# Decoder layer on one core: queries and keys projected turned, two batches at a time, and scores on four row groups of 32

## The chip, the cores and the metric

One NeuronCore of a Trainium2 chip runs the whole program in one launch. It has a matrix engine (TensorE, PE in the profile; its weight loads are listed apart as PEld), three engines for elementwise work (VectorE = DVE, ScalarE = ACT, GpSimd = POOL) and a queue that issues transfers (SyncE = SP). The metric is the device time of one execution in microseconds (us). Three runs of the kernel before took 973.57, 978.23 and 980.93 us; the median is 978.23.

## The reference

A decoder layer over 32 batches of 128 rows of 128 numbers. Causal self-attention has 16 heads of 64, of which the first 32 are turned by rope (halves of 16); cross-attention has 16 query heads of 8 on 4 heads of keys and values; a routed feed-forward of 8 experts, two for each row, closes the layer.

```python
qkv = einsum('bsm,qhdm->bqhsd', x, W_qkv)                 # 16 heads of 64
qk  = qkv[:, :2, ..., :32];  qk = qk * cos + rotate_half(qk) * sin
attn = softmax(where(causal, -inf, Q @ K.T) / sqrt(64))
x = layernorm(x + concat(attn @ V) @ W_o.T)
x = layernorm(x + cross_attention(x, context, masks))     # rope on its 8 dims too
gates = sinkhorn((x @ router_w.T + b) / temp); top two of eight
x = layernorm(x + (x + sum over two experts of gate * (relu(x@wg) * (x@wp)) @ wo))
```

## The kernel before, in words

The program has an attention phase and a feed-forward phase. The attention phase is a software pipeline of 35 slots. Slot s works on four batches at once, one in each stage: **f** (batch s: x transposed, projected to Q, K and V, rope, Q and K transposed), **k** (batch s-1: self-attention), **a** (batch s-2: first layernorm, first half of cross-attention) and **c** (batch s-3: second half of cross-attention, second layernorm, router logits). A slot is full, with all four stages, from s=3 to s=31. From slot 23 on the routing of the first 20 batches is put in pieces into the slots.

Nothing schedules at run time: the work of each engine in a slot is one list written out by hand (`slot` in each engine's block), and every engine walks its own list in order. An instruction that waits holds up everything behind it on its engine. Seven PSUM banks of 512 columns are shared by name: `SlotRing` gives each product a bank (f.Q0 to f.Q5 are the six projections, k.S0 to k.S3 the scores of four heads each, k.PT the turned probabilities, c.PT those of cross-attention, and so on) and counts fillings and drainings. PE may fill a bank only when its last user has been read out (`free`), and readers wait for `filled`.

What the steps below speak of:

- `x_transpose` (transposes are L760) turns x of one batch; ACT copies the result as `xT_hi`, DVE subtracts to get `xT_lo` (L618). `qkv(n)` (L788 to L790) makes 512 columns of Q, K or V with three f32r matmuls, x stationary and the weights moving, rows of the sequence on the partitions.
- Rope of 8 heads at a time: ACT copies the bank to `qk` (`q_copy`); POOL `rope_sin` makes two 128x128 products (L394), DVE `rope_cos` one of 128x256 (L593), POOL `rope_add` adds them (L400). `qk_transpose(n)` then turns four blocks (L760, the rows named `ident,qk`), and ACT and DVE copy them out as `qT`, `kT`.
- `scores(u)` does 8 heads: two causal masks added by a bf16 matmul (L809), then 8 f32 matmuls, each on 64 of the 128 rows of the array (L814); an f32 matmul is two instructions in the trace. Softmax of a fill of four heads: DVE `scores_max` (L584), four exponentials with row sums on ACT (L465), DVE `recip_fill` (L589), POOL `norm_fill` (L385), PE `prob_transpose` (L760, `ident,prob`), a copy, then `pv` and `out_proj` (L844).
- Of the other stages: `xqkv` (L857), `xpv` (L889), `xscores` (L873), the two layernorms (`normalise`, L613) and the transposes of cross-attention's probabilities (L760, `ident,xprob`), which open a slot on PE.

The feed-forward phase walks 78 blocks of 128 gathered rows, with up to `AHEAD` blocks loaded in advance, and ends with the last layernorm.

## Time and profile before

| | before |
|---|---|
| median of three runs | 978.23 us |
| profiled execution | 974.22 us |
| its span | 972.4 us |
| PE busy | 872.7 us (90%) |
| DVE / ACT / POOL busy | 724.4 / 701.1 / 557.3 us |
| first full slot of the loop (s=4) opens | 82.10 us |
| the last slot with stage f (s=31) closes | 734.90 us |
| attention phase ends | 784.8 us |

The profiled execution is one run of the program; its span is the time between its first and last instruction, and 1.8 us lie around it. A timeline row gives a start, a duration, the engine, the source line, what goes out of what, the tile and the count of instructions put together; in square brackets stands how long the engine was idle before, and which instruction of another engine released it. The rows of TensorE overlap at their ends, since its matmuls are pipelined.

### The profile page before, as it was taken

The page shows a single profiled execution, that of the slowest core. Times are in us where ns is not written, and L with a number is a line of the kernel's source. Part 1 is how long each engine was busy: PE and PEld are TensorE (multiplying, and loading weights), DVE is VectorE, ACT ScalarE, POOL GpSimd, SP SyncE. Part 2 cuts the span into 40 slices and gives each one's busy share as a digit, 9 for nine tenths or more (in the row PEclk, how much of TensorE's full clock was granted, in tenths as well). Part 3 has the DMA queues.
Part 4 walks back from the last instruction along what each step waited for, and adds up shares of the span by engine and source line. Part 5 has one row for each costly group of instructions (what it writes and reads, how often), then busy time and mean ns, then how long its engine had stood idle before and what let it go on. Part 6 is the DMA issues. An engine that isn't in the chain of part 4 may idle for free. (4 is left out here: it accounts for less than half of the span.)

```text
span 972.4 us, 23084 instructions
## 1 busy us (share of the span) xinstructions
PE 872.7 (90%) x6694; PEld 676.5 (70%) x6694; DVE 724.4 (74%) x2124; ACT 701.1 (72%) x2471; POOL 557.3 (57%) x846
## 2 busy tenths in 40 slices
PE   4999999999999999999999897799998769998970
PEld 3777777777777777777777765577776447776760
DVE  3678888878888888888888878888887546754773
ACT  3788888888888888888888876588788335454553
POOL 5665555555555555555555665488886215577760
PEclk9999999999999999999999999899999669999995
DMA  4990000000000000000000000010000141114344
GB/s 129 260 105 11 10 8 8 8 8 11 8 8 8 11 10 8 8 8 8 8 10 10 8 9 10 9 31 26 24 24 23 37 120 34 37 55 140 117 119 121
DMA packets 63300, 39.17 MB, mean 40 GB/s; under 512 B 15905, under 2 KB 60193, under 8 KB 63233
## 3 DMA queue, kind: packets, MB, share of 16 engines
q1 hardware_dynamic: 58688, 28.89, 13.2%
q0 software_dynamic: 4544, 9.45, 2.9%
q8 instruction: 35, 0.57, 0.2%
q14 instruction: 33, 0.26, 0.1%
HBM read 21.51 MB, written 16.81 MB: 39 GB/s over the span
## 5 line engine op out<-in xcount | busy, mean ns | idle before, releaser
L465 ACT ACTIVATE prob<-ps,negmax 128x128 f32<-128x128 f32 x512 | 181.2, 412 | 9.8 <-DVE negmax L584 9.8
L385 POOL TENSOR_TENSOR prob<-prob,recip 128x512 f32<-128x512 f32 x128 | 136.8, 1078 | 42.7 <-DVE recip L589 42.6
L473 ACT ACTIVATE xprob<-ps,xmax 128x128 f32<-128x128 f32 x512 | 144.9, 420 | 20.4 <-DVE xmax L584 20.4
L394 POOL TENSOR_TENSOR qk_sin<-qk,sin_sb 128x128 f32<-128x128 f32 x256 | 115.3, 470 | 57.3 <-ACT qk L452 57.0
L465 ACT ACTIVATION_READ_ACCUMULATOR prob<-ps,negmax 128x1 f32 x512 | 129.4, 253 | 0.0
L584 DVE TENSOR_REDUCE xmax<-ps 128x4 f32<-128x512 f32 x128 | 87.2, 688 | 33.4 <-PE ps L873 33.1
L1506 POOL DMA_INDIRECT answered<-ysb,goes_to x78 | 77.0, 987 | 57.1 <-DVE ysb L1597 41.2
L452 ACT ACTIVATE qk<-ps 128x512 f32<-128x512 f32 x128 | 74.0, 604 | 48.8 <-PE ps L790 48.8
L400 POOL TENSOR_TENSOR qk<-qk_cos,qk_sin 128x256 f32<-128x256 f32 x128 | 94.5, 739 | 20.4 <-DVE qk_cos L593 20.4
L409 POOL TENSOR_TENSOR ve<-mv,eps 128x1 f32<-128x1 f32 x64 | 12.1, 189 | 159.6 <-DVE mv L607 159.2
L788 PE MATMUL ps<-w_lo,xT_hi 128*128 128x512 f32 x192 | 91.8, 478 | 7.4 <-DVE xT_lo L618 7.4
L584 DVE TENSOR_REDUCE negmax<-ps 128x4 f32<-128x512 f32 x128 | 84.9, 685 | 16.1 <-PE ps L814 16.1
L760 PE MATMUL ps<-ident,prob 128*128 128x128 f32 x512 | 78.9, 277 | 11.1 <-POOL prob L385 9.8
L814 PEld LDWEIGHTS ps<-kT,qT 64*128 64x128 f32 x1024 | 62.8, 189 | 27.9 <-issue 27.9
L760 PEld LDWEIGHTS ps<-ident,prob 128*128 128x128 f32 x512 | 60.0, 141 | 25.2 <-POOL prob L385 9.7
L790 PE MATMUL ps<-w_hi,xT_hi 128*128 128x512 f32 x192 | 77.5, 404 | 0.0
L789 PE MATMUL ps<-w_hi,xT_lo 128*128 128x512 f32 x192 | 77.4, 403 | 0.0
L760 PE MATMUL ps<-ident,qk 128*128 128x128 f32 x512 | 74.4, 278 | 2.7 <-POOL qk L400 2.7
L814 PE MATMUL ps<-kT,qT 64*128 64x128 f32 x1024 | 75.1, 286 | 0.0
L1347 POOL DMA_INDIRECT placed<-x_all,place x64 | 63.4, 991 | 18.3 <-issue 17.4
L760 PE MATMUL ps<-ident,xprob 128*128 128x128 f32 x512 | 72.6, 280 | 0.0
L834 PE MATMUL ps<-probT,v 128*64 128x128 f32 x1024 | 70.9, 281 | 0.0
(211 smaller groups left out, 2246.0 us busy)
## 6 DMA issues: line engine op xcount, KB each, us to landing
xg<-placed SPq DMA_DIRECT2D x8, 528.0 KB, 7.0
yq<-answered SPq DMA_DIRECT2D x8, 512.0 KB
placed<-blank_x SPq DMA_DIRECT2D x1, 3008.0 KB, 25.4
xf<-in_x SPq DMA_DIRECT2D x32, 64.0 KB, 1.9
xres<-in_x SPq DMA_DIRECT2D x32, 64.0 KB
cx<-in_ctx SPq DMA_DIRECT2D x32, 64.0 KB, 1.8
out_y<-yo SPq DMA_DIRECT2D x8, 256.0 KB, 2.4
placed<-blank_x SPq DMA_DIRECT2D x1, 1984.0 KB, 23.8
```

Source lines behind the costliest of these rows:

```text
L385: nc.gpsimd.tensor_tensor(prob[:, n], prob[:, n], recip[:, n, :, None].broadcast_to([128, 4, S]), ALU.mult).then_inc(normed, 1)
L394: last = nc.gpsimd.tensor_tensor(sines[:, :, side, :], part[:, :, 1 - side, :], table, ALU.mult)
L400: nc.gpsimd.tensor_tensor(qk[:, 8 * n:8 * n + 8, 0:ROPE], qk_cos[:, 8 * n:8 * n + 8, :], qk_sin[:, 8 * n:8 * n + 8, :], ALU.add).then_inc( ...
L465: last = nc.scalar.activation(prob[:, n, j, :], bank(name)[:, j * S:(j + 1) * S], ACT.Exp, bias=negmax[:, n, j:j + 1], accum_out=sums[:, n ...
L473: last = nc.scalar.activation(xprob[:, n, g, :], bank(name)[:, g * S:(g + 1) * S], ACT.Exp, bias=xmax[:, n, g:g + 1])
L584: nc.vector.tensor_reduce(dst, bank(name).rearrange("p (j s) -> p j s", j=4), AX_X, ALU.max, negate=True).then_inc(done, 1)
L760: return nc.tensor.transpose(dst, src, ident[:])
L788: nc.tensor.matmul(dst, xT_hi[:], w_lo[:, cols], start=True, stop=False)
L789: nc.tensor.matmul(dst, xT_lo[:], w_hi[:, cols], start=False, stop=False)
L790: done(f"f.Q{n}", nc.tensor.matmul(dst, xT_hi[:], w_hi[:, cols], start=False, stop=True))
L814: last = nc.tensor.matmul(dst[r][:, j * S:(j + 1) * S], qT[q][rows, 4 * u + j, :], kT[q][rows, 4 * u + j, :], start=False, stop=(j == 3), ...
L1506: nc.gpsimd.indirect_dma_start(answered[g], bass.IndirectOffsetOnAxis(goes_to[g][:, j:j + 1], 0), ysb[:, i, :], None, bounds_check=plan.si ...
```

## The change

Queries and keys are computed turned. In an even slot x of two batches is transposed (`f.XT0`, `f.XT1`, both in bank 2). The weights are now stationary, and x of the two batches moves past them, 256 columns at a time: Q of both batches in the even slot, K of both in the odd slot, 24 f32r matmuls in each. The weights are put in an order in which a rope pair's halves lie in the same partitions of neighbouring blocks, so that the result is in the layout that the scores read; `qk_transpose`, its 16 transposes a slot and the four copies behind them are gone. Rope runs on these blocks over all 64 dims, with tables that hold 1 and 0 where nothing is turned: `rope_cos`, `rope_sin` and `rope_add` are one pass of 128x512 each, four of each in a slot, through two buffers (`raw`, `crossed`). V of a batch is made a slot later (stage v, `values(0)`, `values(1)`, the old form), so the pipeline has five stages and 36 slots, and the loop turns over four slots.

`scores()` does all 16 heads at once, in four banks: four masks, then 32 matmuls on 32 rows each, four neighbours on four row groups. `normalise` of the first layernorm writes one copy instead of two. The lists of all engines are written in a new order and the banks given out anew. At the start the weights come in thirds, and PE turns the rope tables before they are used; some blank tiles moved into `xprobT`, which the first slot of stage c waits for; `AHEAD` is 3 instead of 7; routing starts at slot 24.

```diff
-STAGE = {"f": 0, "k": 1, "a": 2, "c": 3}
+EVEN = ("f.XT0", "f.XT1")
+STAGE = {"f": 0, "v": 1, "k": 2, "a": 3, "c": 4}
...
-            "c.PT0": 0, "f.XT": 4, "c.PT1": 3, "c.PT2": 6, "k.S0": 1, "k.S1": 2, "f.Q0": 6, "a.T": 0, "c.PT3": 4, "f.Q1": 5,
...
+            "c.PT0": 6, "c.PT1": 1, "c.PT2": 4, "k.S0": 1, "k.S1": 0, "k.S2": 6, "k.S3": 3, "f.XT0": 2, "f.XT1": 2, "c.PT3": 5,
...
             def rope_sin(s, n):
                 drained(pool, s, f"f.Q{n}")
-                for side in range(2):
-                    table = sin_sb[:, None, side * ROPE // 2:(side + 1) * ROPE // 2].broadcast_to([128, 8, ROPE // 2])
-                    last = nc.gpsimd.tensor_tensor(sines[:, :, side, :], part[:, :, 1 - side, :], table, ALU.mult)
-                last.then_inc(sin_done, 1)
+                wait(pool, roped, 4 * s + n - 1)
+                nc.gpsimd.tensor_tensor(crossed[n % 2][:], raw[n % 2][:, ::-1], sinT[:, :, None, :].broadcast_to([128, 2, 2, S]),
+                                        ALU.mult).then_inc(sin_done, 1)
...
+            def q_copy(s, r, n):
+                wait(act, cos_done, 4 * s + n - 1)
+                wait(act, sin_done, 4 * s + n - 1)
+                copy(s, f"f.Q{n}", raw[n % 2][:].rearrange("p a b s -> p (a b s)"), 1.0 if r % 2 else DK ** -0.5)
...
                 def x_transpose():
-                    pe.wait_ge(xf_loaded[p], loads(f, p))
-                    done("f.XT", transpose(free("f.XT")[:, 0:S], xf[p][:]))
+                    for i in range(2):
+                        pe.wait_ge(xf_loaded[i], loads(f, 0))
+                        done(f"f.XT{i}", transpose(free(f"f.XT{i}")[:, 0:S], xf[i][:]))
...
+                    hi, lo = xT_hi[r // 2], xT_lo[r // 2]
+                    for ab in range(2):
+                        at = (8 * p + 2 * n + ab) * S
+                        part = dst[:, 2 * ab * S:2 * (ab + 1) * S]
+                        nc.tensor.matmul(part, w_lo[:, at:at + S], hi[:], start=True, stop=False)
+                        nc.tensor.matmul(part, w_hi[:, at:at + S], lo[:], start=False, stop=False)
+                        last = nc.tensor.matmul(part, w_hi[:, at:at + S], hi[:], start=False, stop=True)
+                    done(f"f.Q{n}", last)
...
-                def scores(u):
+                def scores():
...
+                    pe.wait_ge(roped, 4 * (s - p))
...
+                    for g in range(4):
+                        for ab in range(2):
+                            for n in range(4):
+                                rows = slice(32 * n, 32 * n + 32)
+                                last = nc.tensor.matmul(dst[n][:, g * S:(g + 1) * S], qR[pair][rows, g, ab, p, :], kR[rows, g, ab, p, :],
+                                                        start=False, stop=(g == 3 and ab == 1), skip_group_check=True)
```

The first place is PE's queue from the scores on. In the kernel before, between the second piece of the scores and the first turning of probabilities, it reads (names as in the code; a name after `waits` is what the instruction waits for):

```order
L809 MATMUL ps<-causal,identb 128x512 [waits bank_drained0,bank_drained3]
L809 MATMUL ps<-causal,identb 128x512
L814 MATMUL ps<-kT,qT 128x128 x8
L857 MATMUL ps<-xwq_sb,xcT 128x128 [waits bank_drained4,bank_drained0]
L858 MATMUL ps<-xwkv_sb,xcT 128x64
L760 MATMUL ps<-ident,prob 128x128 [waits bank_drained6,normed]
L760 MATMUL ps<-ident,prob 128x128 x3
L788 MATMUL ps<-w_lo,xT_hi 128x512 [waits bank_drained1]
```

and in the changed kernel, in an even slot, from the wait for the scores' operands on (the REGISTER_ALU and ISA rows carry waits alone; the transposes for cross-attention and the first projections follow):

```order
L74 REGISTER_ALU [waits roped]
L74 ISA [waits bank_drained6,bank_drained0,bank_drained1]
L872 MATMUL ps<-causal,identb 128x512 [waits bank_drained3]
L872 MATMUL ps<-causal,identb 128x512 x3
L878 MATMUL ps<-kR,qR 128x128 x32
L833 ISA
L74 REGISTER_ALU [waits xf_loaded0]
L817 MATMUL ps<-ident,xf 128x128 [waits bank_drained2]
L74 REGISTER_ALU [waits xf_loaded1]
L817 MATMUL ps<-ident,xf 128x128 [waits bank_drained2]
L817 MATMUL ps<-ident,xprob 128x128 [waits bank_drained5,bank_drained2]
L817 MATMUL ps<-ident,xprob 128x128 x3
```

All scores now stand in one piece ahead of everything else of the slot but cross-attention's transposes, and the two transposes of x (`ident,xf`) are in the same bank, the second behind the draining of the first.

The second place is POOL, from the start of rope and softmax in a slot. Before, from the first rope product to the third normalisation:

```order
L394 TENSOR_TENSOR qk_sin<-qk,sin_sb 128x8x16 x2
L384 ISA
L385 TENSOR_TENSOR prob<-prob,recip 128x512
L398 ISA
L400 TENSOR_TENSOR qk<-qk_cos,qk_sin 128x8x32
L311 ISA
L394 TENSOR_TENSOR qk_sin<-qk,sin_sb 128x8x16 x2
L384 REGISTER_ALU
L385 TENSOR_TENSOR prob<-prob,recip 128x512
L405 TENSOR_TENSOR xr<-xt 128x160
L384 REGISTER_ALU
L385 TENSOR_TENSOR prob<-prob,recip 128x512
```

and in the changed kernel, from the first normalisation to the second rope product, behind which the third normalisation stands:

```order
L418 TENSOR_TENSOR prob<-prob,recip 128x512
L345 ISA
L74 ISA
L424 TENSOR_TENSOR crossed<-raw,sinT 128x512
L429 REGISTER_ALU
L431 TENSOR_TENSOR qR<-qR,crossed 128x512
L417 REGISTER_ALU
L418 TENSOR_TENSOR prob<-prob,recip 128x512
L435 TENSOR_TENSOR xr<-xt 128x160
L345 REGISTER_ALU
L424 TENSOR_TENSOR crossed<-raw,sinT 128x512
```

The first rope product has moved behind the first normalisation; between the first and the second there are still a product and a sum, both now 512 elements a partition, and one more product stands between the second and the third.

The third place is DVE from the first maximum of the scores to the first reciprocal. Before:

```order
L584 TENSOR_REDUCE negmax<-ps 128x4
L307 REGISTER_ALU
L560 COPY xcT<-ps 128x256
L307 REGISTER_ALU
L584 TENSOR_REDUCE negmax<-ps 128x4
L311 REGISTER_ALU
L593 TENSOR_TENSOR qk_cos<-qk,cos_sb 128x256
L307 ISA
L560 COPY xprobT<-ps 128x512
L589 RECIPROCAL recip<-sums 128x4
```

and in the changed kernel, in an even slot, right behind the first two maxima:

```order
L673 TENSOR_TENSOR xT_lo<-ps,xT_hi 128x128
L672 REGISTER_ALU
L673 TENSOR_TENSOR xT_lo<-ps,xT_hi 128x128
L341 ISA
L598 COPY xcT<-ps 128x256
L635 TENSOR_REDUCE negmax<-ps 128x4
L341 REGISTER_ALU
L635 TENSOR_REDUCE negmax<-ps 128x4
L341 REGISTER_ALU
L598 COPY xprobT<-ps 128x512
L640 RECIPROCAL recip<-sums 128x4
```

All four maxima now stand ahead of the first reciprocal, and in an even slot the two subtractions for x as well; rope's first pass over cosines, which stood ahead of it, follows it now.

## Rows read from the trace of the kernel before

**Rows 1.** busy time of each engine by stretch: us, busy us (instructions), clock, DMA share, GB/s

```profile
82.10:307.25 225.15, 220.76 (x1843) 173.37 (x1842) 183.91 (x511) 186.66 (x672) 124.64 (x210) 1.00 0.03 9
...
734.90:754.30 19.40, 16.75 (x152) 12.39 (x151) 14.56 (x44) 15.22 (x62) 12.33 (x16) 1.00 0.07 22
754.30:784.80 30.50, 19.76 (x85) 12.23 (x83) 14.90 (x47) 8.91 (x29) 7.58 (x12) 0.58 0.10 29
```

**Rows 2.** TensorE in time order, one slot: start us, us, engine, line, tiles, count, idle

```profile
312.48 0.60 PE L809 MATMUL ps<-causal,identb 128*128 128x512 bf16 x2
313.02 1.16 PE L814 MATMUL ps<-kT,qT 64*128 64x128 f32 x16
314.11 0.49 PE L857 MATMUL ps<-xwq_sb,xcT 128*128 128x128 f32 x2
...
315.08 0.65 PE L760 MATMUL ps<-ident,prob 128*128 128x128 f32 x4 [0.31 <-POOL prob L385]
...
318.15 0.40 PE L788 MATMUL ps<-w_lo,xT_hi 128*128 128x512 f32 x1
318.38 0.39 PE L789 MATMUL ps<-w_hi,xT_lo 128*128 128x512 f32 x1
...
326.32 1.09 PE L760 MATMUL ps<-ident,qk 128*128 128x128 f32 x8
327.17 0.71 PE L873 MATMUL ps<-xkT,xqT 128*128 128x512 f32 x2
...
327.83 1.95 PE L844 MATMUL ps<-wo_sb,oT 128*128 128x128 f32 x16
...
329.76 0.64 PE L760 MATMUL ps<-ident,xprob 128*128 128x128 f32 x4
```

**Rows 3.** TensorE in a narrow window: the first four instructions of line 889

```profile
316.35 0.64 PE L889 MATMUL ps<-xprobT,xv 128*32 128x512 f32 x4
```

**Rows 4.** VectorE in time order, the same slot and the start of the next

```profile
311.53 0.42 DVE L560 COPY xcT<-ps 128x256 f32<-128x256 f32 x1 [0.40 <-PE ps L760]
...
313.67 0.16 DVE L589 RECIPROCAL recip<-sums 128x4 f32<-128x4 f32 x1
314.21 1.29 DVE L584 TENSOR_REDUCE negmax<-ps 128x4 f32<-128x512 f32 x2 [0.38 <-PE ps L814]
...
324.73 1.36 DVE L584 TENSOR_REDUCE xmax<-ps 128x4 f32<-128x512 f32 x2 [0.61 <-PE ps L873]
...
326.61 0.34 DVE L613 TENSOR_SCALAR x<-y,mv,rstd 128x128 f32<-128x128 f32 x1
...
331.03 0.69 DVE L560 COPY xprobT<-ps 128x512 f32<-128x512 f32 x1
```

**Rows 5.** costliest groups: line engine op, out<-in xcount | busy, mean ns | idle before

```profile
L465 ACT ACTIVATE prob<-ps,negmax 128x128 f32<-128x128 f32 x512 | 181.2, 412 | 9.8 <-DVE negmax L584 9.8
```

**Rows 6.** GpSimd in time order, the same slot

```profile
313.91 1.04 POOL L385 TENSOR_TENSOR prob<-prob,recip 128x512 f32<-128x512 f32 x1 [1.04 <-DVE recip L589]
314.91 0.72 POOL L400 TENSOR_TENSOR qk<-qk_cos,qk_sin 128x256 f32<-128x256 f32 x1
...
316.43 1.22 POOL L385 TENSOR_TENSOR prob<-prob,recip 128x512 f32<-128x512 f32 x1
317.61 0.53 POOL L405 TENSOR_TENSOR xr<-xt 128x160 f32<-128x160 f32 x1
```

**Rows 7.** all engines in time order, the first slot

```profile
9.21 3.46 POOL L379 TENSOR_TENSOR w_lo<-prob,w_hi 128x1536 fp32r<-128x1536 f32 x1 [5.03 <-ACT w_hi L457]
...
12.96 0.18 DVE L570 CAST qm_all<-qm_u 128x32 f32<-128x32 uint8 x1 [3.35 <-DMA eidx_sb<-in_eidx]
```

**Rows 8.** TensorE in time order, first scores and first full slot

```profile
22.71 0.59 PE L809 MATMUL ps<-causal,identb 128*128 128x512 bf16 x2 [0.50 <-ACT kT L452]
...
82.10 0.64 PE L760 MATMUL ps<-ident,xprob 128*128 128x128 f32 x4
```

**Rows 9.** the tile blank_ends: duration ns min/median/max, first and last start us

```profile
L342 SPq DMA_DIRECT2D placed<-blank_ends x2: 7992/10269/12546, 31.7 to 53.8; - x2
```

More of the change, by code:

```diff
@@ L29 @@
 SINKHORN_ITERS = 3
-AHEAD = 7
+AHEAD = 3
 class SlotRing:
@@ L224, in attention_phase @@
         w_hi_ready = sem("w_hi_ready")
-        w_lo_ready = [sem(f"w_lo_ready{half}") for half in range(2)]
+        w_lo_ready = [sem(f"w_lo_ready{third}") for third in range(3)]
         xf_loaded = [sem(f"xf_loaded{p}") for p in range(2)]
@@ new lines, in values @@
+                def values(n):
+                    if isinstance(s, int) and s == 1 and n == 0:
+                        pe.wait_ge(w_lo_ready[2], 1)
+                    dst = free(f"v.V{n}")
+                    pair, rows = (r - 1) % 4 // 2, slice((1 - p) * S, (2 - p) * S)
+                    cols = slice((4 + n) * COLS, (5 + n) * COLS)
+                    nc.tensor.matmul(dst, xT_hi[pair][:, rows], w_lo[:, cols], start=True, stop=False)
+                    nc.tensor.matmul(dst, xT_lo[pair][:, rows], w_hi[:, cols], start=False, stop=False)
+                    done(f"v.V{n}", nc.tensor.matmul(dst, xT_hi[pair][:, rows], w_hi[:, cols], start=False, stop=True))
@@ L929, in slot @@
                 if on(k):
-                    scores(0)
-                if on(f):
-                    qkv(0)
+                    scores()
+                if on(f) and p == 0:
+                    x_transpose()
+                if isinstance(s, int) and s == 0:
+                    pe.wait_ge(pads_made, 2)
+                    for i in range(2):
+                        last = transpose(ps[:, 7, i * S:(i + 1) * S], turning[i].rearrange("p h a i -> p (h a i)"))
+                    last.then_inc(tables_turned, 1)
+                if on(c):
+                    xprob_transpose(3)
                 if on(a):
                     xc_transpose()
-                if on(c):
-                    xprob_transpose(3)
                 if on(f):
-                    qkv(1)
-                if on(k):
-                    scores(1)
+                    qk(0)
+                    qk(1)
                 if on(a):
```

422 lines of the change are left out of this document (218 added, 204 removed), and 6 rows, old and new, of the table ring.

## The prediction

> **What bounds it now.** I read the slices of the page first, then the busy time by stretch, then one slot engine by engine. PE is busy in nine tenths of almost every slice, and the stretch table says it closer: ten full slots take 225.15 us, 22.5 each, of which PE works 220.76, or 22.1 each; DVE and ACT work 18.4 and 18.7, POOL 12.5, at the full clock [rows 1]. So before, the full slots are bound by TensorE, and the waits of the slot's chains (scores, maximum, exponential, reciprocal, normalisation, transposes, values) lie under its work: the longest wait before a probability transpose that my slot shows is 0.31 us [rows 2]. Where stage f is missing this turns round: the next slot has a fifth less to do on PE (16.75 us) and still takes 19.40 [rows 1]. That is what a slot of these chains costs when nothing fills their waits, and the reader should keep it in mind, because the change takes work from PE and adds work to the chains.
>
> **What PE saves.** The 16 transposes go: eight start 0.85 us before the next row, 0.106 each [rows 2], so 1.7 a slot. The scores take two pieces of 1.63 now (0.54 for two masks, 1.09 to the next row) [rows 2]. After: four masks, 1.0; then 32 matmuls, 64 instructions. Sixteen instructions on two row groups take about 0.9, 0.112 a pair, and 16 on all rows (1.93 to the next row) 0.12 each [rows 2], so a pair runs together; four that hold separate parts of the array start together too [rows 3]. I take 0.112 for a quartet: 16 x 0.112 = 1.79, and 2.9 for all, 0.3 less than 3.26. The projections: 24 instructions of 256 columns for 12 of 512. The 512 columns have 0.40 in their row but the next follows at 0.23 [rows 2]; half of it is 0.115, close to the 0.112 of a short f32 one, and so the sum stays. If each took 0.23 whole, 2.8 more, of which 2.1 fall into the waits below and 0.7 show. PE's work is then 22.1 - 1.7 - 0.3 = 20.1 a slot.
>
> **What waits.** I walked the new lists in order, with the durations of the rows. First an odd slot; t=0 is the first transpose of cross-attention's probabilities.
> The scores need four banks at once, one of them that of c.PT0. Before, this copy starts 1.27 after those transposes do and takes 0.69 [rows 2, 4], so the scores start at 1.96 instead of 1.31 (+0.65), and the last quartet is at T = 4.75.
> DVE takes its first maximum 0.3 after that [rows 2, 4]. Ahead of the first reciprocal now lie two maxima (1.29), the copy a.T (0.42), two maxima (1.29) and a copy (0.69) [rows 4]: 3.69, less the overlap of about 0.05 that neighbours have, and the reciprocal is at T+3.7. The four exponentials of the first fill (4 x 0.41 [rows 5], from T+0.9 on) are done a microsecond earlier; DVE's order costs the time, not ACT. From the reciprocal to the normalisation 0.24, from there to the transposes 1.17 [rows 2, 4, 6]: PE may turn the first probabilities at T+5.1 = 9.85. It comes there at 8.05 (a transpose group of 0.64, two transposes, two projections of which the second waits for bank 2, and 0.49 [rows 2]). Wait: 1.8. Before, the second piece of the scores and a projection lay in this gap.
> POOL sets the next two. A rope pass of 512 elements is not in the trace; the nearest are 0.72 for 256 elements and 1.04 to 1.22 for the normalisation, the same shape and kind [rows 6]. I take 1.0; the bounds are 0.72 and 1.22. Between the first and second normalisation stand a product and a sum: the second probabilities come three passes after the first, at 12.85, where PE has about 2.3 of work (transposes, values, L889): wait 0.7. The third come after xr (0.53 in its row, 0.49 without the overlap [rows 6]), a product and a normalisation, at 15.3, against 1.7 of work: wait 0.8.
> Then PE has work up to the turning of x2 at 22.0, whose chain is now later: c.Y, moments, a rope pass that stands ahead of two maxima of 1.36, and a normalise of 0.34 [rows 4] bring it to 23.0: wait 1.0. The last is out_proj (1.95) [rows 2]. Slot: 20.1 + 0.65 + 1.8 + 0.7 + 0.8 + 1.0 = 25.0 us.
> In an even slot the second transpose of x needs bank 2 drained of the first, which DVE does behind two maxima: T + 0.3 + 1.3 + 0.25 instead of T + 0.2, so 1.65 later; the transposes for a.T, which DVE's next maxima stand behind, move with it, and the slot is 26.7.
> DVE, ACT and POOL stay below these slots: POOL's rope is eight passes of 1.0 where it was four sums of 0.72 and eight short products, about 15 in all of 25.
>
> **The sum.** From the profiled execution, 974.2 us (the median of the runs shown, 978.2, is 0.4% above it).
> Start. Constants are loaded at 12.96 in the first slot [rows 7]; the rope tables, written out, turned on PE and copied back, end some 1.7 later, ACT's splits of the last weights, behind the first Q copy, at about 19 (an estimate), and POOL's third of w_lo, which stands ahead of its first rope pass, takes 3.46 x 2/3 = 2.3 [rows 7], to 21.4. Then come 16 rope passes in a row, 16 us, before the scores of slot 2 can start: 37.4, where before they start at 22.71 [rows 8]. With slots 2, 3 and 4 at 20, 22 and 26.7 (the no-f slot's 19.40 and up) s=5 opens at 106.0, where s=4 opened at 82.10 [rows 8]: +23.9.
> Middle. Before, s=4 to s=31 take 652.8 us [rows 1, 8], 28 x 22.5 and 22.4 for routing. After, 27 slots remain: 14 x 25.0 + 13 x 26.7 = 697, and 15 of the routing's 22 (some falls into the waits): 712, +59.2.
> Tail. The three slots without f take 19.4 + 30.5 = 49.9 [rows 1]. There are four now, by their kind 22.7 (with V's projection of 1.4), 21 (19.4 and the later bank, x2's wait), and the same 30.5: 74.2, +24.3. The feed-forward phase starts with three blocks loaded instead of seven: +0.5.
> 974.2 + 23.9 + 59.2 + 24.3 + 0.5 = **1082 us**, 11% slower. What costs nothing: the wait for `cleared` in slot 4, whose transfers were issued between 31.7 and 53.8 us [rows 9] and are asked for at 79.5 (late, they would cost once what is missing); and ACT's two copies less, since ACT does not bind.
>
> **Rivals.**
> Half of the waits (0.18). Speaks for it: a rope pass may be nearer 0.72, and neighbours on POOL overlap. At 0.72 the odd slot loses 0.8 of waiting, and if x of the second batch does not wait, the even one 1.65 more: 24.3 on average, 1.5 less x 27 = 40, and 5 at the start (16 x 0.28): 1037.
> TensorE stays the bound (0.18; the other side). It decides if the first probabilities come by T+3.3, when PE gets there, and not at T+5.1, and the next two within 4.0 of it instead of 5.5. Then the slot is PE's 20.1 and today's 0.4: 20.5 x 27 + 22.4 = 576, -77; with a start of +18 and a tail of +21, 937. Against it: the no-f slot, which waits with less in its chains. Even is at a slot of about 21.9; I give 0.14 to faster and 0.04 to within 1%.
> The quartets do not start together (0.06). Then each of the 64 instructions takes the 0.056 at which 16 follow each other [rows 2]: 3.58 instead of 1.79, all of it on the way to the first maximum, +1.8 x 27 = +48: 1130. Against it: the four of [rows 3].
> The Trainium skill, "TensorE: Matmul & The Clock Gate", section "Wait — 56ns, not 53.3ns?", speaks for it: where matmuls are decoded by the sequencer's own program, each costs some 62 ns, and this binds when the array's work is shorter. By that, an estimate is 64 x 0.062 = 4.0 us, 2.2 more a slot. The trace does not agree as far as [rows 3] goes, four starts in one row of 0.64.
>
> **The numbers.** The forecast has 0.58; 1082, by itself 1055 to 1120 (POOL's pass between 0.9 and 1.2, the projections at 0.115 or 0.23 each: +0.7 x 27 = 19). The range goes from 1005, which leaves out the rival of the other side, to 1135, which takes in the last. One per cent is about what a measurement of this kernel can tell from no change: faster 0.14, same 0.04, slower 0.82.
>
> **What would show it.** In the profile after: slots of about 25.0 and 26.7 in turn, PE busy four fifths of a full slot; some 3.3 us of waiting a slot ahead of the transposes of `prob`, released by POOL, 1.0 ahead of the transpose of x2, released by DVE, and in even slots 1.6 ahead of the second transpose of x; 64 score instructions in 1.8 us; projections at 0.115 each; the first scores near 37. It would be wrong if PE's idle time ahead of `prob` stays under 1 us a slot, or if POOL's passes take 0.7 and less, or if the slots hold a wait that this walk does not have: a bank's, or ACT's.

## The result

The changed kernel takes 1226.64 us (median of ten runs, 1222.62 to 1234.34), the kernel before, on the same chips, 975.37 us (ten runs): 1.258 times as long (95% interval 1.254 to 1.262). The direction was forecast, the size was not: 1226.6 lies outside the range of 1005 to 1135 and 145 above the 1082. The profiled execution took 1228.4 us (span 1226.6), and it is the one that the rows below are from.

Busy time by stretch of the kernel after (us, then busy us with instructions of PE, PEld, DVE, ACT, POOL, then the granted clock, DMA share, GB/s): 27 full slots, the tail without stage f, an even and an odd slot, and one in which the loop jumps back:

```profile
125.50:964.80 839.30, 629.87 (x5742) 487.10 (x5741) 601.18 (x1357) 498.44 (x1782) 511.09 (x485) 0.91 0.03 9
964.80:1039.40 74.60, 53.52 (x453) 35.73 (x451) 43.37 (x131) 39.64 (x148) 33.55 (x44) 0.87 0.07 23
403.80:434.70 30.90, 21.84 (x215) 16.90 (x214) 22.11 (x49) 17.71 (x64) 17.77 (x17) 0.98 0.04 10
434.70:463.20 28.50, 23.22 (x215) 18.06 (x213) 21.25 (x47) 18.02 (x65) 17.75 (x17) 0.88 0.02 6
337.10:374.20 37.10, 27.32 (x215) 21.45 (x215) 22.15 (x49) 19.30 (x69) 17.76 (x17) 0.82 0.03 10
```

A full slot was bound by PE, 22.1 of 22.5 us at clock 1.00 [rows 1]. Now PE works 21.8 of 30.9 and 23.2 of 28.5, and no other engine is full either: DVE 22.1 and 21.3, POOL 17.8. PE's work did fall (in an odd slot of an experiment below, at clock 1.00, it is 20.1); what is lost is waiting, and rows of PE that run at a lower clock. The odd slot, in PE's order:

```profile
437.03 1.03 PE L872 MATMUL ps<-causal,identb 128*128 128x512 bf16 x4 [0.68 <-DVE xprobT L598]
437.99 2.07 PE L878 MATMUL ps<-kR,qR 32*128 32x128 f32 x64
...
445.18 0.65 PE L817 MATMUL ps<-ident,prob 128*128 128x128 f32 x4 [2.06 <-POOL prob L418]
...
446.73 1.94 PE L952 MATMUL ps<-xprobT,xv 128*32 128x512 f32 x8
449.21 1.11 PE L817 MATMUL ps<-ident,prob 128*128 128x128 f32 x4 [0.54 <-POOL prob L418]
...
452.24 0.93 PE L817 MATMUL ps<-ident,prob 128*128 128x128 f32 x4
...
461.11 0.33 PE L817 MATMUL ps<-ident,x 128*128 128x128 f32 x1 [1.84 <-DVE x_all L667]
```

The waits in square brackets stand where [rows 2] has 0.31 or none: ahead of the scores 0.68, of the probabilities 2.06 and 0.54, of x2 1.84. The 64 score instructions do take 2.07 us. `xpv` (L952 here, L889 before) takes 1.94 in this slot and 1.06 in the even slot before it. The page's groups say which instructions grew (busy us, mean ns, idle before them):

```profile
L418 POOL TENSOR_TENSOR prob<-prob,recip 128x512 f32<-128x512 f32 x128 | 156.5, 1232 | 224.2 <-DVE recip L640 224.1
...
L424 POOL TENSOR_TENSOR crossed<-raw,sinT 128x512 f32<-128x512 f32 x128 | 178.5, 1394 | 0.0
...
L431 POOL TENSOR_TENSOR qR<-qR,crossed 128x512 f32<-128x512 f32 x64 | 83.3, 1302 | 5.5 <-DVE qR L647 1.8
...
L647 DVE TENSOR_TENSOR qR<-raw,cosT 128x512 f32<-128x512 f32 x64 | 76.2, 1192 | 6.5 <-ACT raw L483 6.4
```

A rope pass on GpSimd takes 1.29 to 1.39 us on average, the normalisation 1.23, and the cosine product on DVE 1.11 to 1.19. In the slot above the same instructions read, on GpSimd:

```profile
443.65 1.40 POOL L418 TENSOR_TENSOR prob<-prob,recip 128x512 f32<-128x512 f32 x1 [6.58 <-DVE recip L640]
445.01 1.27 POOL L424 TENSOR_TENSOR crossed<-raw,sinT 128x512 f32<-128x512 f32 x1
446.36 1.27 POOL L431 TENSOR_TENSOR kR<-kR,crossed 128x512 f32<-128x512 f32 x1
447.59 1.49 POOL L418 TENSOR_TENSOR prob<-prob,recip 128x512 f32<-128x512 f32 x1
...
450.76 2.11 POOL L418 TENSOR_TENSOR prob<-prob,recip 128x512 f32<-128x512 f32 x2
...
455.88 1.27 POOL L431 TENSOR_TENSOR kR<-kR,crossed 128x512 f32<-128x512 f32 x1
...
457.84 0.55 POOL L441 TENSOR_TENSOR rstd<-ve,mhalf 128x1 f32<-128x1 f32 x1
```

and on VectorE:

```profile
443.49 0.66 DVE L647 TENSOR_TENSOR kR<-raw,cosT 128x512 f32<-128x512 f32 x1
...
446.47 1.70 DVE L647 TENSOR_TENSOR kR<-raw,cosT 128x512 f32<-128x512 f32 x1
```

One instruction has two durations. The cosine product takes 0.66 at 443.49, where GpSimd is idle as it starts, and 1.70 at 446.47, where GpSimd's sum runs on to 447.63 and the product ends 0.54 after it, about its own length. GpSimd's normalisations, in turn, take 1.40 and 1.49 where such a product is under way as they start. A rope pass with nothing from DVE at its start takes 1.27.

### The profile page after: what moved, and what is told of

Same layout as the page of the kernel before. It is cut to its first block and busy times, and to the rows that moved or that the text cites. A ratio compares the mean times of both kernels' runs of the same rounds, so it can differ in the third digit from the quotient of the medians.

```text
span 1226.6 us, 24554 instructions
## 1 busy us (share of the span) xinstructions
PE 900.8 (73%) x7592; PEld 691.0 (56%) x7592; DVE 821.6 (67%) x2042; ACT 686.0 (56%) x2410; POOL 724.6 (59%) x718
## 5 line engine op out<-in xcount | busy, mean ns | idle before, releaser
L424 POOL TENSOR_TENSOR crossed<-raw,sinT 128x512 f32<-128x512 f32 x128 | 178.5, 1394 | 0.0
L439 POOL TENSOR_TENSOR ve<-mv,eps 128x1 f32<-128x1 f32 x64 | 24.7, 387 | 130.7 <-DVE mv L661 130.7
L483 ACT ACTIVATE raw<-ps 128x512 f32<-128x512 f32 x128 | 77.5, 606 | 37.1 <-PE ps L851 19.7
L849 PE MATMUL ps<-xT_hi,w_lo 128*128 128x256 f32 x256 | 88.6, 346 | 11.8 <-ACT raw L483 7.9
L431 POOL TENSOR_TENSOR qR<-qR,crossed 128x512 f32<-128x512 f32 x64 | 83.3, 1302 | 5.5 <-DVE qR L647 1.8
L431 POOL TENSOR_TENSOR kR<-kR,crossed 128x512 f32<-128x512 f32 x64 | 82.5, 1288 | 5.7 <-DVE kR L647 1.9
L817 PE MATMUL ps<-ident,xprob 128*128 128x128 f32 x514 | 73.6, 290 | 15.3 <-issue 7.0
L647 DVE TENSOR_TENSOR qR<-raw,cosT 128x512 f32<-128x512 f32 x64 | 76.2, 1192 | 6.5 <-ACT raw L483 6.4
L907 PE MATMUL ps<-wo_sb,oT 128*128 128x128 f32 x512 | 77.9, 317 | 1.5 <-issue 1.5
L850 PE MATMUL ps<-xT_lo,w_hi 128*128 128x256 f32 x256 | 76.9, 300 | 0.0
L851 PE MATMUL ps<-xT_hi,w_hi 128*128 128x256 f32 x256 | 76.6, 299 | 0.0
L647 DVE TENSOR_TENSOR kR<-raw,cosT 128x512 f32<-128x512 f32 x64 | 71.3, 1114 | 7.9 <-ACT raw L483 7.9
## 6 DMA issues: line engine op xcount, KB each, us to landing
placed<-xprobT SPq DMA_DIRECT2D x1, 1984.0 KB, 24.2
```

Of the source, the lines that this page charges most:

```text
L424: nc.gpsimd.tensor_tensor(crossed[n % 2][:], raw[n % 2][:, ::-1], sinT[:, :, None, :].broadcast_to([128, 2, 2, S]), ALU.mult).then_inc(sin ...
L431: nc.gpsimd.tensor_tensor(dst, dst, crossed[n % 2][:], ALU.add).then_inc(roped, 1)
L483: nc.scalar.activation(dst, bank(name, n), ACT.Copy, scale=scale).then_inc(ring.drained[ring.bank(name)], 1)
L647: nc.vector.tensor_tensor(dst.rearrange("p a b s -> p (a b) s"), raw[n % 2][:].rearrange("p a b s -> p (a b) s"), cosT[:, None, :].broadca ...
L817: return nc.tensor.transpose(dst, src, ident[:])
L849: nc.tensor.matmul(part, w_lo[:, at:at + S], hi[:], start=True, stop=False)
```

## The experiments

Two theories at the start. **A**: the slots are long because single instructions come late to PE (the first reciprocal, the turning of the second x, rope between the normalisations), so putting them earlier gives the time back. **B**: the passes of rope that went to GpSimd are the cause, by their length and by the way GpSimd and DVE hold each other up; then GpSimd's whole queue, from the first normalisation to the second layernorm, sets the slot, and its order matters little. Each experiment was one run beside one of the kernel before on the same chip (971.9 to 975.7 us); differences are against 1226.6.

**Loop written out** (`e1_straight`)

```diff
-            for s in range(8): ...
-            with eng.Fori(2, ROUTE_SLOT // 4) as turn: ...
-            for s in range(ROUTE_SLOT // 4 * 4, B + 4):
+            for s in range(B + 4):
```

> The changed kernel with its loop of four slots written out (36 slots in a row, nothing else changed). In the changed kernel the slots that open a turn of the loop take 37.1, 34.0 and 37.6 us with 29.6 after them, where other pairs of slots take 30.8 and 28.5: 7.4, 4.2 and 8.0 more, 19.6 in all, and TensorE and VectorE stand 2 to 3 us there with nothing to wait for. Theory that this is code that has to be fetched again at the jump back: about 1207 us, no slot over 33 before the routing. Rival, that it is the amount of code and not the jump: no gain, 1226 or more, the lost time spread over the slots.

1215.04, 11.6 less. The slots with a jump of the loop are 37.1, 34.0 and 37.6 us long in the kernel after. At the first jump PE and DVE start late with nothing to wait for ("issue"):

```profile
339.56 2.13 PE L817 MATMUL ps<-ident,xprob 128*128 128x128 f32 x12 [2.14 <-issue]
```

```profile
340.71 0.29 DVE L653 TENSOR_TENSOR y<-ps,xres 128x128 f32<-128x128 f32 x1 [2.98 <-issue]
```

Written out, these waits are gone, though the code is longer: the jump makes them, and what happens at it no run shows. In slots 10 to 23 18.3 of the 20 come back (416.2 us for 434.5); the whole gains less because slots 24 to 31, those with routing, take 259.9 for 252.2. Three even slots of this kernel, alike but for the clock, and the same 16 matmuls in the second and the third:

```profile
154.30:184.40 30.10, 23.34 (x215) 18.30 (x215) 21.82 (x49) 18.63 (x68) 17.73 (x17) 0.89 0.04 10
...
274.70:307.40 32.70, 24.91 (x214) 20.52 (x214) 22.08 (x49) 18.46 (x67) 17.76 (x17) 0.87 0.03 9
...
457.20:487.30 30.10, 20.90 (x215) 16.50 (x215) 21.82 (x49) 18.40 (x68) 17.75 (x17) 1.00 0.04 10
```

```profile
304.08 3.49 PE L899 MATMUL ps<-wo_sb,oT 128*128 128x128 f32 x16
```

```profile
485.50 1.96 PE L899 MATMUL ps<-wo_sb,oT 128*128 128x128 f32 x16
```

The slot at 0.87 is 2.6 us longer than the one at 1.00, and the one at 0.89 is not longer at all. `out_proj` took 1.95 in [rows 2], 1.96 in the slots at 0.89 and 1.00, and 3.49 in the one at 0.87. In the slot at 0.89 the slow rows are six projections ahead of the third probabilities, 0.21 each instead of 0.12, where PE would have waited for GpSimd; behind `out_proj` no wait is left that could take its longer rows in. So a low clock costs time where its rows stand behind the slot's last wait, and little where they fall into a wait.

**The four normalisations in a row** (`e2_norms_first`): rope's passes stand behind them on GpSimd, and DVE's third and fourth reciprocals earlier.

```diff
                     norm_fill(k, 0)
-                    rope_sin(s, 0)
-                    rope_add(s, r, 0)
                     norm_fill(k, 1)
...
-                    rope_sin(s, 1)
                     norm_fill(k, 2)
                     norm_fill(k, 3)
+                    rope_sin(s, 0)
+                    rope_add(s, r, 0)
+                    rope_sin(s, 1)
                     rope_add(s, r, 1)
...
```

> The changed kernel with the four normalisations in a row on GpSimd, ahead of all rope passes, and the reciprocals of the third and fourth fill earlier on VectorE for it. Theory A (my prediction's walk: the waits ahead of the second and third probability transposes, 0.5 us each and the slow clock that they bring, set the slot): the slot loses about 2 us, 27 x 2 = 54, about 1170. Theory B (GpSimd's whole queue from the first normalisation to the second layernorm's reciprocal root, 13.5 us in an odd slot, sets the slot, since x2 waits for it and out_proj stands behind x2): the queue keeps its length, the waits move to the transpose of x2 (1.9 us now, then 3 to 4), and the time stays within 1210 to 1230.

1254.85: slower by 28. The waits before the second and third probabilities do go, as A has it, and come back before the transpose of x2, larger. GpSimd, VectorE and TensorE of one slot of this kernel, each in time order:

```profile
593.34 1.26 POOL L431 TENSOR_TENSOR kR<-kR,crossed 128x512 f32<-128x512 f32 x1
...
594.83 0.55 POOL L441 TENSOR_TENSOR rstd<-ve,mhalf 128x1 f32<-128x1 f32 x1
595.34 1.26 POOL L424 TENSOR_TENSOR crossed<-raw,sinT 128x512 f32<-128x512 f32 x1
```

```profile
595.41 1.27 DVE L664 TENSOR_SCALAR x<-y,mv,rstd 128x128 f32<-128x128 f32 x1 [1.55 <-POOL rstd L441]
596.61 1.42 DVE L664 TENSOR_SCALAR x_all<-y,mv,rstd 128x128 f32 x1
```

```profile
598.08 0.33 PE L814 MATMUL ps<-ident,x 128*128 128x128 f32 x1 [4.49 <-DVE x_all L664]
```

The layernorm's `rstd` stands behind rope's third sum; the two writes of the normalised x2, 0.34 in [rows 4], take 1.27 and 1.42 beside GpSimd's next pass; PE waits 4.49. This order keeps all six passes in the queue between the first normalisation and x2. That is theory B's mechanism. B did not have the loss: `out_proj`, right behind that wait, takes 3.65 in this slot and 2.02 in the odd slot shown above. In 25 of the 27 full slots it takes over 2.4, in the kernel after in 11, and that is 21 us in all; x2 itself is turned 0.3 later a slot.

**Rope small on GpSimd** (`e5_small_rope`): product and sum on 8 of the 128 columns; the rest of rope is left out.

```diff
...
-                nc.gpsimd.tensor_tensor(dst, dst, crossed[n % 2][:], ALU.add).then_inc(roped, 1)
+                nc.gpsimd.tensor_tensor(dst[:, :, :, 0:8], dst[:, :, :, 0:8], crossed[n % 2][:, :, :, 0:8], ALU.add).then_inc(roped, 1)
```

> The changed kernel with rope's product with the sines and its sum on GpSimd cut to 8 of 128 columns of each block; it leaves out the rest of rope's rotation. Everything else, orders and waits, stays. Theory (GpSimd's rope passes of 1.27 to 1.73 us are what makes the slot longer): the waits ahead of the second and third probability transposes and of x2 go, the one of 2 us ahead of the first stays; odd slots near 23.7, even ones near 25.4, first scores 15 to 20 us earlier: 1065 to 1085 us. Rival (scores in one piece and VectorE's order ahead of the first reciprocal): these stay, a slot loses under 1 us, 1185 or more.

1078.09, 148.6 less, within what was expected. This settles who pays: rope's passes on GpSimd, with what they do to DVE and to the clock, carry three fifths of the 251 us. Odd slots fall to 24.1 (clock 1.00), even ones to 26.1 (clock 0.93); PE works 20.09 in an odd slot at clock 1.00, the forecast's 20.1. What stays of waiting, in one odd slot on PE:

```profile
416.83 0.81 PE L872 MATMUL ps<-causal,identb 128*128 128x512 bf16 x3 [0.94 <-DVE xprobT L598]
...
424.76 0.65 PE L817 MATMUL ps<-ident,prob 128*128 128x128 f32 x4 [2.07 <-POOL prob L418]
...
436.27 0.33 PE L817 MATMUL ps<-ident,x 128*128 128x128 f32 x1 [0.83 <-DVE x_all L667]
```

So the waits ahead of the scores (0.94), of the first probabilities (2.07) and of x2 are there without rope too.

**Cosine product out of PSUM** (`e6_cos_bank`): the same pass on DVE, but one operand read from the bank.

```diff
-                nc.vector.tensor_tensor(..., raw[n % 2][:].rearrange(...), cosT[...], ALU.mult)
+                nc.vector.tensor_tensor(..., bank(f"f.Q{n}").rearrange(...), (cosT if r % 2 else causal_f)[...], ALU.mult)
...
```

> The changed kernel with rope's product with the cosines reading the PSUM bank instead of the copy in SBUF (the scale of the queries is in its table); the bank is drained by VectorE then, and the third of the four products stands one place earlier. In the changed kernel this VectorE pass takes 0.66 us alone and up to 1.79 beside a GpSimd pass, and GpSimd's passes take 1.73 instead of 1.27 (products) and 1.40 to 1.49 instead of 1.06 (normalisations) when it comes in. Theory (the two engines hold each other up when both work from SBUF alone): VectorE's pass is at 0.7 everywhere, the products at 1.27, the normalisations at 1.06, about 1 us less a slot and 4 at the start: about 1195. Rival (the longer passes come from something else, such as both reading the same tile or the tile being written): no change in the durations, 1226.

1176.96, 49.7 less, 18 below what was expected. In the page's groups on GpSimd, and DVE's product between 200 and 600 us by line:

```profile
L419 POOL TENSOR_TENSOR prob<-prob,recip 128x512 f32<-128x512 f32 x128 | 134.4, 1059 | 220.6 <-DVE recip L644 220.5
...
L425 POOL TENSOR_TENSOR crossed<-raw,sinT 128x512 f32<-128x512 f32 x128 | 163.8, 1280 | 1.3 <-ACT raw L518 1.3
```

```profile
L651 DVE TENSOR_TENSOR qR<-ps,causal_f 128x512 f32<-128x512 f32 x28 | 19.0, 677 | 0.0
```

Normalisation 1.23 to 1.06, rope's product 1.39 to 1.28, DVE's pass 1.19 to 0.68, which it is in every slot now. One of the four products was also put ahead of a short division, and DVE drains the bank now, so that ScalarE's copy no longer waits for the product before; GpSimd's products had not waited for that copy (0.0 idle in their group above). No work was taken away. So most of the difference is two engines holding each other up over operands in SBUF. The Trainium skill, "SBUF — State Buffer", section "Who interferes with whom", says so: a VectorE instruction with two inputs in SBUF contends with a GpSimd instruction that reads SBUF, since its second input comes through the read interface that the two share, and one with at most one input in SBUF, outside VectorE's modes that use two ports, does not contend. By that, a pass that reads PSUM should keep its own duration, and this run agrees: 0.677. Summed over the 27 full slots, x2 is turned 36 us sooner after its slot opens, and `out_proj`, which has the full clock in every slot now, takes 14 us less.

**The two turnings of x together** (`e3_x_joint`): beside each other in the bank, one readout, so the second does not wait for the first.

```diff
-                        done(f"f.XT{i}", transpose(free(f"f.XT{i}")[:, 0:S], xf[i][:]))
+                        done(f"f.XT{i}", transpose(bank(f"f.XT{i}")[:, i * S:(i + 1) * S], xf[i][:]))
...
```

> The changed kernel with the two transposes of x of an even slot put beside each other in bank 2 and read out together (one copy and one subtraction of 256 columns each), so that the second does not wait until the first is drained. My prediction put 1.65 us of an even slot on that wait; in the changed kernel it shows as 1.3 and 0.26 us ahead of two rows of TensorE, and even slots are 2.3 us longer than odd ones. Theory: the work behind it (a.T's copy, two maxima, the first reciprocal) comes 1.5 us earlier, and so does the rest of the slot: about 17 x 1.5 = 25 less, about 1200 us, odd and even slots within 1 us. Rival, that the slot's end is set elsewhere: the wait goes and the time stays, 1220 or more.

1207.14, 19.5 less, where 25 was expected. The even slot falls from 30.8 to 29.6; the odd one stays at 28.5. Of the 1.65 forecast for this wait 1.2 is confirmed.

**First reciprocal earlier** (`e4_recip_early`): ahead of the fourth maximum and a copy.

```diff
                     scores_max(s, "k.S2", negmax[:, 2, :], maxed)
+                    recip_fill(s, 0)
                     scores_max(s, "k.S3", negmax[:, 3, :], maxed)
...
-                if on(k):
-                    recip_fill(s, 0)
```

> The changed kernel with VectorE's first reciprocal moved ahead of the fourth maximum and a copy. In an odd slot it starts 3.6 us after the last score now, while the exponentials that it needs end at 2.35 us after it. Theory (VectorE's order makes the first wait): it comes 1.1 us earlier, GpSimd's whole queue behind it too, the wait of 2.06 us ahead of the first probability transpose is about 1.0, and the slot loses 1 us: 27 to 30 less, about 1198. Rival (ScalarE's exponentials or GpSimd's later passes set it): the first wait shrinks, but x2's grows by as much, 1220 to 1228.

1206.39, 20.2 less, where 27 to 30 was expected: 0.7 a slot, where 1.3 us of DVE's work was passed. A is right in small: both orders cost something, and neither is the bulk.

**All of it together**, in four steps that build on each other. `e8_all`: e1, e3, e4 and e6, three normalisations ahead of rope's first product and the fourth right behind it, `rstd` ahead of rope's last four passes, the cosine products later on DVE, PE released after the first write of x2, two banks exchanged.

```diff
-            ... "a.KT": 5, "c.T": 3, "k.PT3": 4, ...
+            ... "a.KT": 5, "c.T": 6, "k.PT3": 3, ...
-                last.then_inc(done, 1)
+                nc.vector.tensor_scalar(dst, y[:], mv[:, 0:1], rs[:, 0:1], ALU.subtract, ALU.mult).then_inc(done, 1)
```

> The changed kernel with all found causes taken away together: no loop, both x transposes at once, cosines from the PSUM bank, the first reciprocal early, GpSimd's normalisations ahead of nearly all rope passes and the second layernorm's reciprocal root ahead of the last four, x2 released to TensorE after its first write, and two banks exchanged (c.T and k.PT3) so that the late queries' copy holds nothing up. The run with rope cut on GpSimd has odd slots of 24.1 us with 20.1 of work and 4.0 of waits; here about 1 of the first wait, 0.8 ahead of x2 and the even slot's 1.5 should go as well. Theory (the causes add up): slots near 22.3, 27 x 22.3 + 19 for routing, s=5 opening near 117 and tail and feed-forward phase as now (75 + 187): 1000 to 1015 us. Rival (another wait takes their place): 1050 or more.

1137.25, over 120 above what was expected. The late cosine products now read the banks and hold them: PE waits 3.6 and 3.4 us in two slots for their draining. In this order e6's cure has a price of its own.

`e9_all_and_pe`: DVE's copy of c.PT0 first in the slot, and V's first projection ahead of the first probabilities.

```diff
-                if on(k):
-                    prob_transpose(0)
                 if on(v_):
                     values(0)
+                if on(k):
+                    prob_transpose(0)
```

> The run before with two more edits: VectorE's copy of c.PT0, on which the scores wait (0.7 to 0.9 us a slot), ahead of the first layernorm's residual, and half of V's projection moved on TensorE ahead of the first probability transpose, into its wait. Theory: 0.7 us a slot for the first and up to 0.7 for the second: slots of 21.0 to 21.6, 965 to 985 us, no slower than the kernel before. Rival (VectorE, 19 us busy in a slot, or ScalarE, 18, has become the limit): no more than 5 us less than the run before.

1111.84, 25.4 less but far from 985. One odd slot of it on PE:

```profile
437.06 0.50 PE L857 MATMUL ps<-w_lo,xT_hi 128*128 128x512 f32 x1 [0.64 <-DVE xprobT L591]
...
438.49 0.63 PE L811 MATMUL ps<-ident,prob 128*128 128x128 f32 x4 [0.47 <-DVE kR L642]
...
441.62 0.63 PE L811 MATMUL ps<-ident,prob 128*128 128x128 f32 x4 [1.50 <-DVE kR L642]
...
452.07 0.33 PE L811 MATMUL ps<-ident,x 128*128 128x128 f32 x1 [1.13 <-DVE x L662]
```

The slots that were read have clock 1.00, and 25.6 to 26.5 us. Two waits are for banks that the cosine products read (`kR`), and x2's is still there.

`e10_order`: DVE's first two cosine products, x's subtraction, the copy c.PT3, the first reciprocal, the division and the second layernorm earlier, x's transposes ahead of the scores; `e11_start`: the last third of `w_lo` behind the first rope passes on GpSimd.

```diff
+                    rope_cos(s, r, 0)
                 if on(a):
                     cross_rope(s, a, p)
                 if on(k):
                     recip_fill(s, 1)
                 if on(f):
-                    rope_cos(s, r, 0)
+                    rope_cos(s, r, 1)
```

> The run with all causes and the two TensorE edits (slots of 25.6 and 26.5 us, TensorE at full clock) has these waits left in an odd slot: 0.64 for bank 5 ahead of V, 0.47 and 1.50 ahead of the first two probability transposes, both for a bank that VectorE's product with the cosines drains late, 0.4 for xo, 1.1 for x2. This run moves work in the lists alone: on VectorE c.PT3's copy and the first reciprocal ahead of the third maximum, the first two cosine products each ahead of what they held up, the division and the second layernorm each one place earlier; on TensorE the transposes of x ahead of the scores. Theory (these waits are orders, no engine is full): 4 us less a slot, 21.5 on average, 27 x 4.3 = 116 less: 985 to 1000 us. Rival (VectorE's 19 and GpSimd's 16 us of work with their collisions are a limit of 24 or more): 1065 or more.

> The run with the moved lists, and GpSimd's third of the split of the weights (2.5 us) behind the first slot's rope passes instead of ahead of them. Theory (GpSimd's queue alone sets when the first scores start): they start 2.5 us earlier and the whole is 2.5 us shorter. Rival (V's projection, which needs that third, comes too late in the second slot and holds TensorE up): no gain or a loss of up to 3 us.

1087.15 and 1087.53: the first 24.7 less, a quarter of what its theory expected, the second nothing, though its first scores come 0.8 us earlier (42.89 for 43.70). Slots are 24.6 to 24.7 at clock 1.00, and 26.2 at 0.93. PE's longest wait is now 2.21, ahead of the transposes of `xq_pad`.

`e14_xqk_late`: these transposes and DVE's work on keys moved behind the cross-attention output.

```diff
-                if on(a):
-                    xqk_transpose()
...
                     xout()
+                if on(a):
+                    xqk_transpose()
```

> The run with the moved lists (24.65 us a slot, 26.2 where the clock falls; TensorE works 20.3, its longest wait left is 2.21 us ahead of the transposes of cross-attention's queries, for VectorE's three small instructions from SBUF, which take 3 us beside GpSimd's rope) and these transposes moved on TensorE behind the fourth probabilities, the last queries' projection and xout, with the copies and the division moved to suit. Theory (also this wait is an order's): 2.2 us less in 27 slots and no slots with the clock down: slots near 22.4, 1010 to 1025 us; what is left over the kernel before is then the start (31 us) and the longer tail (28). Rival (VectorE between c.O and the second layernorm has no room): x2 comes later by as much, 1065 or more.

1071.66, 15.9 less; 1010 to 1025 was expected. One slot on PE:

```profile
373.94 0.30 PE L812 MATMUL ps<-ident,xo 128*128 128x128 f32 x1 [1.10 <-ACT probT L476]
...
376.32 0.66 PE L812 MATMUL ps<-ident,xq_pad 128*128 128x128 f32 x4 [0.69 <-DVE xq_pad L717]
```

The 2.21 became 0.69, and 1.10 appeared ahead of the transposes of `xo`, for a bank that ACT reads out. Slots are 24.7 to 24.8, no shorter than those of the run before at clock 1.00; what was gained is above all that none ahead of the routing falls to 26.2 any more. So the wait that was removed came back at other places; in the steps before, it did so in part.

**The scores in one piece, in the kernel before** (`e12_before_scores_once`, `e13_before_scores_once_b`): no rope is moved; the second piece stands right behind the first, on banks given out anew. The second kernel keeps c.O in its old bank.

```diff
                     scores(0)
+                    scores(1)
...
-                if on(k):
-                    scores(1)
```

> The kernel before, with its two pieces of scores one behind the other at the place of the first (three banks exchanged for it, nothing else changed): the one-piece scores of the change alone, without its rope, its projections and its other orders. Theory from my walk (the second piece filled the wait ahead of the first probability transpose): that wait grows from 0.3 to about 2 us, the second fill's comes earlier, full slots 23.5 to 24.5 instead of 22.5, about 1010 to 1030 us. Rival (the projections still fill it): within 5 us of before, 970 to 980.

> The kernel before with its scores in one piece, once more, with c.O left in its bank 0: in the first such run 1.69 of the 3.1 us that a slot lost were a projection that waited for c.O's bank, which my exchange of banks had made, and 0.83 (for the copy of c.PT3) and 0.62 (for the first normalisation, 0.31 before) were waits between the scores and the first probabilities. Theory (the one piece itself costs the 0.83 and 0.3 more of the first wait): slots of 23.6 to 24.0, 1005 to 1020 us. Rival (the one piece costs nothing and all of it was the banks): 975 to 985.

1072.71, above its theory and its rival, and 1022.94, 3 above its theory. The first is no measure of the scores: c.O's new bank adds a wait of 1.69 us a slot. The second is 47 us above the kernel before, slots 24.1 to 24.2 instead of 22.5, with two waits on PE:

```profile
313.79 0.49 PE L857 MATMUL ps<-xwq_sb,xcT 128*128 128x128 f32 x2 [0.83 <-DVE xprobT L560]
...
315.07 0.65 PE L760 MATMUL ps<-ident,prob 128*128 128x128 f32 x4 [0.62 <-POOL prob L385]
```

That is 0.83 for the copy c.PT3 and 0.62 where [rows 2] has 0.31. DVE's list is unchanged, but ahead of c.PT3 stands the copy a.T, whose transposes PE now makes behind both pieces. So about a fifth of the loss can be had without touching rope; what part the three banks that were given out anew (k.S3, f.Q1, c.OT) have in it was not tried. None of the versions is faster than the kernel before.

## Why the prediction missed the size

**The step that failed** is the price of a rope pass on GpSimd: "I take 1.0; the bounds are 0.72 and 1.22". It is 1.27 alone and about 1.73 where DVE's cosine product had started, both outside the bounds. The nearest row taken, the normalisation [rows 6], has the same shape, but its second operand is one number for 128 elements; undisturbed it takes 1.06 (e6), and rope's two full operands 1.27. The trace before had the price, in its shorter rope passes. Their groups on its page:

```profile
L394 POOL TENSOR_TENSOR qk_sin<-qk,sin_sb 128x128 f32<-128x128 f32 x256 | 115.3, 470 | 57.3 <-ACT qk L452 57.0
...
L400 POOL TENSOR_TENSOR qk<-qk_cos,qk_sin 128x256 f32<-128x256 f32 x128 | 94.5, 739 | 20.4 <-DVE qk_cos L593 20.4
```

128 elements more cost 0.27 us; carried on to 512 that is an estimate of 1.28, and by it the lower bound of 0.72, the time of 256 elements, had no ground. The Trainium skill, "GPSIMD Engine Reference", section "3.1 Elementwise — side-by-side cycle accounting", has some 2.6 cycles an element for two inputs; an estimate from it, at the 1.2 GHz that the section reckons with, is 512 x 2.6 / 1.2 = 1109 ns, to which the dispatch of an instruction comes, for which it has no figure on this engine. The trace has 0.16 us more than that. The normalisation's two durations in [rows 6], 1.04 and 1.22, were read as a spread; they are one instruction without and with a DVE product from SBUF beside it.

The gap of 146 us between the profiled execution and the forecast, term by term:

- **Start**, +19.5. The first rope pass begins at 21.62 (forecast 21.4). The 16 passes take 25.4 us instead of 16, so the first scores come at 47.04 instead of 37.4; slots 2 to 4 are longer by as much again. GpSimd's first, a later and its last pass, and TensorE's first scores:

```profile
21.62 1.32 POOL L424 TENSOR_TENSOR crossed<-raw,sinT 128x512 f32<-128x512 f32 x1
...
29.27 1.73 POOL L424 TENSOR_TENSOR crossed<-raw,sinT 128x512 f32<-128x512 f32 x1
...
45.72 1.26 POOL L431 TENSOR_TENSOR kR<-kR,crossed 128x512 f32<-128x512 f32 x1
```

```profile
47.04 1.89 PE L872 MATMUL ps<-causal,identb 128*128 128x512 bf16 x4 [11.29 <-POOL kR L431]
```

- **Slots**, +102: 28.5 and 30.8 instead of 25.0 and 26.7. By e6 about 34 of it are GpSimd and DVE holding each other (its slots are 27.4 and 29.4). Another 44 is an estimate: six passes between the first normalisation and x2, 0.27 longer each, in 27 slots. The rest, some 24, was not measured apart.
- **Slots 5 to 9**, +5.5: they take 152.6 us, where three of 28.5 and two of 30.8 would be 147.1. Their `out_proj` takes 2.85 to 3.49 instead of 2.02, 6.0 in all.
- **Loop**, +20: three jumps, not in the walk. The loop before jumps too, every two slots; PE has no idle time there, and DVE 0.5 us. With a body of four slots PE's is 2.1 to 2.5, and DVE's 2.9 to 3.3. e1 gives back 18.3 in these slots. That the length of the body is the cause is likely and was not tried by itself.
- **Routing**, right: slots 24 to 31 take 252.2 us, 15.0 more than four pairs of 28.5 and 30.8; 15 was forecast.
- **Tail** and feed-forward, 74.6 for 74.2, and 187.2 where it was 187.6. The tail's sum is right by luck: its parts are 24.5, 23.6 and 26.4, where 22.7, 21 and 30.5 stood.

**The walk itself held** in its places and not in its lengths. The scores wait for c.PT0 (they start 2.19 after the slot, forecast 1.96); the reciprocal comes at T+3.6 (3.7); the waits stand before the first probabilities, 2.06 (1.8), the second, 0.54 (0.7), and x2, 1.84 (1.0). The third, forecast at 0.8, has none in this odd slot, where the rows of PE between the second and the third run at the lower clock; the even slot before it, at 0.98, has 2.05, 1.69, 0.91 and 1.94. But each of them begins later by what GpSimd has lost until then: the first probabilities at 10.3 (9.85), the second at 14.4 (12.85), the third at 17.4 (15.3), x2 at 26.3 (23.0). Here the walk was incomplete in kind: it added up waits by place. In e2 the middle waits go, GpSimd's queue from the first normalisation to `rstd` keeps its length (443.65 to 457.84 here, 14.2 us; 14.4 there), and x2 comes no earlier: in the changed kernel that queue sets when x2 is turned.

**Also right**: PE's work of 20.1 in an odd slot (e5: 20.09); quartets that start together (64 instructions, and 2.0 us to the next row), by which the rival of single starts falls; projections at 0.12 each. "TensorE stays the bound" is refuted by the waits, and by e5 even where rope costs GpSimd next to nothing. "Half of the waits" fell because a pass is not near 0.72.

**What stays open.** The best version has slots of 24.7 where PE works 21, DVE 20, ACT 18 and GpSimd 16. Whether its 3.5 us of waits are one more question of order, or what four engines with this much work and these chains cost, was not settled: each reordering removed a wait and gave back less than it, or only the clock.

## What to carry to other kernels

Work taken off the engine that binds, and put on one that seems half idle, is to be priced by where it stands in that engine's queue between two things that the binding engine waits for, not by the engine's busy share: 5 us more in GpSimd's queue (12.5 to 17.8 a slot) cost more than 2 us less on TensorE (22.1 to 20.1) could bring. Where one row of the trace shows two durations of the same instruction, look for the engine beside it before taking their mean. And try a pass of the exact shape and operands before building on the nearest one, or carry on from two shorter passes of the same kind.

## What was not expected of the hardware

- GpSimd, 512 elements a partition, float32: two full operands 1.27 us, one operand constant over 128 elements 1.06; `rstd` on one element 0.55.
- DVE's pass with both operands in SBUF took 0.66 alone and up to 1.70 beside GpSimd in the slot shown; reading one operand from PSUM 0.68 throughout. In that slot even a product of 128x32 in SBUF and the second 128x128 write of x2 took 1.03 and 1.35.
- A jump of the slot loop: up to 2.5 us without work on PE and 3.3 on DVE with four slots in the body; none on PE and 0.5 on DVE with two.
- In the slots shown the granted clock is 0.82 to 1.00, and single rows run partly at the lower of its two levels (1.2 and 2.4 GHz): `out_proj` 3.49 instead of 1.96, `xpv` 1.94 instead of 1.06. What that costs depends on the place: 2.6 us in one even slot of e1, nothing in another, and 21 of the 28 us that e2 lost. What brings the clock down was not settled: the slots of e9 wait 4.8 to 5.5 us and hold 1.00 up to the routing, those of e10 and e11 wait some 3.7 at clock 1.00, and about every second falls to 0.93.
